# Attention with its output normalised in transposed form by way of DRAM, paired probability-value products and an earlier projection schedule

## The edit

The products of probabilities and values of two steps are issued back to back in every second step, and `prob` has four buffers for three. `ps_o` is no longer transposed on PE: ACT copies it to `o_sb` (two buffers), the sync engine's queue (SP) stores it to DRAM, and it is fetched back in the layout that the output projection reads. The denominators are fetched apart, inverted by DVE, sent through DRAM again to be spread over the partitions, and POOL multiplies (`join`). The jobs `out` and `sT` disappear, with their DVE and ACT parts; `wo` runs in steps 23 to 33 of the next batch. The next batch's projections move from steps 13 to 27 to steps 6 to 40, all but the second half of the queries to step 21 and earlier, and the layer norm moves from 13 to 35. The loads of query stacks wait for the scores that free their place, and no longer for the value products. Residual and normed rows are written in place in `rows`.

```diff
-OUT_STEPS = 2, 6
-ST_STEPS = 3, 5, 9, 11
-WO_STEPS = 4, 7, 10, 12
-XT_STEPS = 13, 15, 16, 17
-KV_STEPS = 19, 21
-VT_STEP = 22
-Q_STEPS = 23, 24, 25, 27
+XT_STEPS = 6, 7, 9, 11
+KV_STEPS = 13, 15
+VT_STEP = 21
+Q_STEPS = 17, 19, 36, 40
+WO_STEPS = 23, 26, 29, 33
...
-PART_STEPS = [22, 23, 25, 26, 27, 30]
+PART_STEPS = [15, 17, 19, 21, 38, 42]
+O_STEPS = 5, 13, 17, 25, 29, 37, 41, 49
+FETCH_STEPS = 27, 34, 42, 49
+RECIP_STEPS = 30, 37, 45, 52
+JOIN_STEPS = 33, 40, 48, 55
...
-LN_STEP = 13
-NORM_STEP = 18
-AMAX_STEP = 21
+LN_STEP = 35
+NORM_STEP = 38
+AMAX_STEP = 42
...
+            def store_o(b, i):
+                u, c = divmod(i, 2)
+                sp.wait_ge(o_read, b * 8 + i + 1)
+                sp.dma_start(o_scr[b, u, :, c * CHUNK:(c + 1) * CHUNK], o_sb[:, c]).then_inc(o_out[c], 16)
+
+            def fetch(b, i):
+                h, c = divmod(i, 2)
+                cols = slice(c * CHUNK, (c + 1) * CHUNK)
+                k = b * 4 + i
+                if k:
+                    sp.wait_ge(joined, k)
...
+                sp.wait_ge(o_out[c], (b * 4 + 2 * h + 2) * 16)
+                src = o_scr[b, 2 * h:2 * h + 2].rearrange("u (j r) n -> u j r n", r=VW)
+                sp.dma_start(denom[:, k % 2], src[:, :, DH, cols].rearrange("u j (b t) -> u j b t", t=NKV * 8)).then_inc(denom_in, 16)
+                sp.dma_start(sT[:, h, cols], src[:, :, 0:DH, cols]).then_inc(sT_in, 16)
+
+            def spread_inverse(b, i):
+                k = b * 4 + i
+                sp.wait_ge(inverted, k + 1)
+                sp.dma_start(inv_scr[b, i].rearrange("h (b t) -> (h b) t", t=NKV * 8), denom_inv[:, k % 2]).then_inc(inv_out, 16)
+                sp.wait_ge(inv_out, (k + 1) * 16)
+                sp.dma_start(spread[:, :], inv_scr[b, i].unsqueeze(1).broadcast_to([2 * NKV, DH, CHUNK])).then_inc(spread_in, 16)
...
+                        if n == PART_STEPS[3] + 2:
+                            store_parts(1, b + 1)
+                        if n == 2 * UNIT_STEPS:
+                            sp.wait_ge(scores, (b * STEPS + 2 * UNIT_STEPS) * NKV)
+                            load_q(0, b + 1)
...
-                elif kind == "out":
-
-                    pe.wait_ge(o_read, b * 8 + i + 1)
-                    for t in range(4):
-                        last = pe.transpose(bank_[:, t * P:(t + 1) * P], o_sb[:, t * P:(t + 1) * P], ident[:, :])
-                elif kind == "sT":
...
                         if slot == PV_SLOT:
-                            if n:
+                            if n and n % 2 == 0:
+                                times_v(b, par, n - 2)
                                 times_v(b, par, n - 1)
...
+            def invert(b, i):
+                k = b * 4 + i
+                dve.wait_ge(denom_in, (k + 1) * 16)
...
+                dve.reciprocal(denom_inv[:, k % 2], denom[:, k % 2]).then_inc(inverted, 1)
...
+            def join(b, i):
+                h, c = divmod(i, 2)
+                cols = slice(c * CHUNK, (c + 1) * CHUNK)
+                k = b * 4 + i
+                pool.wait_ge(sT_in, (k + 1) * 16)
+                pool.wait_ge(spread_in, (k + 1) * 16)
+                pool.tensor_tensor(sT[:, h, cols], sT[:, h, cols], spread[:, :], ALU.mult).then_inc(joined, 1)
```

More of the change, by code:

```diff
@@ L34 @@
 STEPS = UNITS * UNIT_STEPS
+PROBS = 4
+assert UNIT_STEPS % 2 == 0 and STEPS % PROBS == 0
 def step_of(n):
@@ L84 @@
 STEP_ROOM = 384
-PE_ROOM = {"xT": 60, "kv": 180, "q": 180, "vT": 60, "out": 60, "sT": 60, "wo": 180}
-DVE_ROOM = {"kv": 160, "q": 160, "out": 160, "wo": 400}
+PE_ROOM = {"xT": 60, "kv": 180, "q": 180, "vT": 60, "wo": 180}
+DVE_ROOM = {"kv": 160, "q": 160, "wo": 400}
 MAX_STEP = 8
-OUT_STEPS = 2, 6
-ST_STEPS = 3, 5, 9, 11
-WO_STEPS = 4, 7, 10, 12
-XT_STEPS = 13, 15, 16, 17
-KV_STEPS = 19, 21
-VT_STEP = 22
-Q_STEPS = 23, 24, 25, 27
+XT_STEPS = 6, 7, 9, 11
[3 more added lines that the diff above has]
+WO_STEPS = 23, 26, 29, 33
 JOBS = {}
@@ L108 @@
 for _u in range(UNITS):
-    put(_u * UNIT_STEPS + OUT_STEPS[1], "out", 2 * _u)
-    if _u:
-        put(_u * UNIT_STEPS + OUT_STEPS[0], "out", 2 * _u - 1)
     put(_u * UNIT_STEPS + MAX_STEP, "max", (_u + 1) % UNITS, 1 if _u == UNITS - 1 else 0)
-put(OUT_STEPS[0], "out", 2 * UNITS - 1, -1)
-for _i, _s in enumerate(ST_STEPS):
-    put(_s, "sT", _i, -1)
 for _i, _s in enumerate(WO_STEPS):
@@ L124, with due @@
     put(_s, "q", _i, 1)
-SUMSQ_STEP = 3
-RMS_STEP = 7
-SCALE_STEPS = [8, 9, 14, 16]
-PART_STEPS = [22, 23, 25, 26, 27, 30]
+SUMSQ_STEP = 0
+RMS_STEP = 4
+SCALE_STEPS = [5, 6, 9, 11]
+PART_STEPS = [15, 17, 19, 21, 38, 42]
[3 more added lines that the diff above has]
+JOIN_STEPS = 33, 40, 48, 55
+def due(steps, n, b, last):
+    for i, s in enumerate(steps):
+        if s == n:
+            return b, i
+        if s == n + STEPS and b:
+            return b - 1, i
+    return None
 FIRST_JOBS = [("xT", 0), ("xT", 1), ("xT", 2), ("xT", 3), ("kv", 0), ("kv", 1), ("q", 0), ("q", 1), ("vT", 0),
               ("q", 2), ("q", 3)]
-LAST_STEPS = 43, 44, 45, 46
-LAST_JOBS = ("sT", 0), ("wo", 0), ("sT", 1), ("wo", 1)
 W_LOADS = 6 * HALVES + 1
 BUILT, INITS = 3, 2
-LN_STEP = 13
-NORM_STEP = 18
-AMAX_STEP = 21
+LN_STEP = 35
+NORM_STEP = 38
+AMAX_STEP = 42
 LAST_MAX = max(JOBS)
 assert JOBS[LAST_MAX][0] == "max" and LAST_MAX + 2 < STEPS
-NJOB = {"xT": 4, "kv": 2, "q": 4, "vT": 1, "max": UNITS, "out": 2 * UNITS, "sT": 4, "wo": 4}
+NJOB = {"xT": 4, "kv": 2, "q": 4, "vT": 1, "max": UNITS, "wo": 4}
 def banks_at(n, first=False):
@@ L177, in jobs_of @@
                 found[n] = kind, i, b + of, of & 1
-        if last and n in LAST_STEPS:
-            assert n not in found
-            found[n] = *LAST_JOBS[LAST_STEPS.index(n)], b, 0
     return found
@@ L237, in attention_ffn @@
         masked = sb("masked", [P, 2, NKV, P], BF16)
-        prob = sb("prob", [P, 3, NKV, CHUNK])
+        prob = sb("prob", [P, PROBS, NKV, CHUNK])
         w8_sb = prob[:, 0].bitcast(I32).rearrange("p (h n) w -> p h (n w)", h=HALVES)
[L240 to L244, removed]
+        o_sb = sb("o_sb", [P, 2, CHUNK])
+        sT = sb("sT", [P, HALVES, SEQ])
+        denom = sb("denom", [P, 2, NKV * 8])
+        denom_inv = sb("denom_inv", [P, 2, NKV * 8])
+        spread = sb("spread", [P, CHUNK])
         stats = sb("stats", [P, TILES, 6])
@@ L264, in attention_ffn @@
         z_shift = [sb(f"z_shift{p}", [P, TILES]) for p in range(2)]
-        z = [s_sb, resid]
+        z = [prob[:, p].rearrange("p j (t d) -> p (j t) d", d=DM) for p in range(2)]
         ps_t = ctx.enter_context(nc.psum_tensor("ps_t", [P, RING, CHUNK], F32))
@@ L282, in attention_ffn @@
         scratch = nc.dram_tensor("scratch", [3, P, 3, SEQ], BF16).ap()
+        o_scr = nc.dram_tensor("o_scr", [NB, UNITS, P, SEQ], F32).ap()
+        inv_scr = nc.dram_tensor("inv_scr", [NB, 4, 2 * NKV, CHUNK], F32).ap()
         w_in = sem("w_in")
@@ L319, in attention_ffn @@
         o_read = sem("o_read")
-        denom = sem("denom")
+        o_out = [sem(f"o_out{c}") for c in range(2)]
+        sT_in = sem("sT_in")
+        denom_in = sem("denom_in")
+        inverted = sem("inverted")
+        inv_out = sem("inv_out")
+        spread_in = sem("spread_in")
+        joined = sem("joined")
         stats_done = sem("stats_done")
@@ L437, in _ @@
             load_max(0, 0)
-            def batch(b, par, prior, first, last):
[L441 to L460, removed]
+            def store_o(b, i):
+                u, c = divmod(i, 2)
+                sp.wait_ge(o_read, b * 8 + i + 1)
+                sp.dma_start(o_scr[b, u, :, c * CHUNK:(c + 1) * CHUNK], o_sb[:, c]).then_inc(o_out[c], 16)
@@ new lines, in fetch @@
+            def fetch(b, i):
[4 more added lines that the diff above has]
+                    sp.wait_ge(joined, k)
+                if b:
+                    sp.wait_ge(full["wo"], (b - 1) * 4 + 2 * c + 2)
+                sp.wait_ge(o_out[c], (b * 4 + 2 * h + 2) * 16)
+                src = o_scr[b, 2 * h:2 * h + 2].rearrange("u (j r) n -> u j r n", r=VW)
+                sp.dma_start(denom[:, k % 2], src[:, :, DH, cols].rearrange("u j (b t) -> u j b t", t=NKV * 8)).then_inc(denom_in, 16)
+                sp.dma_start(sT[:, h, cols], src[:, :, 0:DH, cols]).then_inc(sT_in, 16)
@@ new lines, in spread_inverse @@
+            def spread_inverse(b, i):
[4 more added lines that the diff above has]
+                sp.dma_start(spread[:, :], inv_scr[b, i].unsqueeze(1).broadcast_to([2 * NKV, DH, CHUNK])).then_inc(spread_in, 16)
+            def batch(b, par, prior, first, last):
+                for n in range(STEPS):
+                    if n == 0:
+                        if not first:
+                            sp.wait_ge(scores, b * STEPS * NKV)
+                        load_q(1, b)
+                    if at := due(O_STEPS, n, b, last):
+                        store_o(*at)
+                    if at := due(FETCH_STEPS, n, b, last):
+                        fetch(*at)
+                    if at := due(RECIP_STEPS, n, b, last):
```

(93 more changed lines are left out.)

## The computation

```python
xn = x * lax.rsqrt(mean(x * x, -1) + EPS) * norm_w
q, k, v = heads(xn @ w_q), heads(xn @ w_k), heads(xn @ w_v)      # 16, 4 and 4 heads of 16
q, k = q * rf, k * rf                                            # rf: a table by row and column
scores = where(causal, einsum('brknd,bkmd->brknm', q5, k) / 4, -inf)
s = einsum('brknm,bkmd->brknd', softmax(scores), v)              # q5: 4 x 4 x 1024 x 16
y = layernorm(x + (x + s @ w_o))
x_scale = max(abs(y).max() / 127, EPS)                           # over all 8 sequences
out = layernorm(y + (y + (clip(round(y / x_scale)) @ weight_int8.T) * x_scale * weight_scale.T + bias))
```

## The kernel as it stood

| | us |
|---|---|
| median of 3 executions | 1321.42 |
| lowest, highest | 1316.32, 1322.9 |
| the profiled execution: its own time | 1317.25 |
| its span in the profile | 1315.5 |
| PE busy in the span | 1151.6 (88%) |
| DVE busy | 1049.1 (80%) |
| ACT busy | 915.5 (70%) |
| POOL busy | 418.1 (32%) |

### Its profile

The page is one execution under the profiler, slowest core; times in us unless marked ns, Lnnn a source line. Parts: engine busy times, 40 slices in busy tenths (PEclk is TensorE's granted clock), DMA queues, the critical chain, the costliest instruction groups (busy, mean ns, idle before and its releaser), DMA issues.

```text
span 1315.5 us, 23418 instructions
## 1 busy us (share of the span) xinstructions
PE 1151.6 (88%) x7460; PEld 503.6 (38%) x7460; DVE 1049.1 (80%) x3829; ACT 915.5 (70%) x2138; POOL 418.1 (32%) x628
## 2 busy tenths in 40 slices
PE   5599979998999989998999899998999899985552
PEld 2123423543344334542354334433444344323441
DVE  5688769886988868887988698887888798933895
ACT  4057757785778758686778577876878576874785
POOL 2013522243222512352234322251235212111774
PEclk9579989998999989998999899998999899998676
DMA  3732642106030513024210503051302430000133
GB/s 109 147 50 65 182 81 35 17 10 101 26 51 1 96 39 50 2 44 91 37 15 14 96 27 50 1 102 34 50 2 62 74 43 8 2 2 0 37 108 112
DMA packets 44250, 68.23 MB, mean 52 GB/s; under 512 B 8672, under 2 KB 25824, under 8 KB 44128
## 3 DMA queue, kind: packets, MB, share of 16 engines
q1 hardware_dynamic: 44128, 66.74, 25.9%
HBM read 41.81 MB, written 24.12 MB: 50 GB/s over the span
## 4 chain that ended last, share of the span: by engine, by line
PE 57%; DMA 11%; DVE 10%; POOL 7%; issue 6%; ACT 6%; SPq 2%; POOLq 0%; ACTq 0%; DVEq 0%
PE ps_o L583 17%; PE ps_t L565 15%; PE ps_m L551 15%; DMA qst<-scratch 7%; DVE maxes L927 4%; PE ps_j L527 4%; ACT prob L749 3%; DMA scratch<-parts 3%; DVE masked L933 2%; PE ps_j L494 2%; POOL rest L1100 2%; POOL parts L1106 2%; PE ps_j L514 2%; POOL prob L1144 1%; SPq L404 1%
## 5 line engine op out<-in xcount | busy, mean ns | idle before, releaser
L749 ACT ACTIVATE prob<-ps_t 128x512 f32<-128x512 f32 (+3 forms) x1536 | 686.3, 496 | 300.0 <-PE ps_t L565 297.8
L927 DVE TENSOR_REDUCE maxes<-ps_m 128x1 f32<-128x512 f32 (+3 forms) x1152 | 627.7, 568 | 80.2 <-PE ps_m L551 74.2
L551 PE MATMUL ps_m<-kst,qst 96*128 96x512 bf16 (+3 forms) x1536 | 459.1, 340 | 69.5 <-DMA qst<-scratch 63.0
L565 PE MATMUL ps_t<-qst,kst 99*128 99x512 bf16 (+3 forms) x1536 | 486.3, 333 | 3.3 <-DMA qst<-max_rows 1.5
L1144 POOL TENSOR_SCALAR_AFFINE_SELECT prob<-prob 128x512 f32<-128x512 f32 x256 | 162.6, 635 | 640.0 <-ACT prob L749 640.0
L583 PE MATMUL ps_o<-prob,vst 128*32 128x512 f32 (+3 forms) x3072 | 333.8, 507 | 3.8 <-ACT o_sb L758 2.5
L933 DVE CUSTOM_DVE_ANT_0 masked<-ps_m,causal 128x128 bf16<-128x128 f32 x1024 | 266.3, 282 | 73.9 <-PE ps_m L551 72.6
L551 PEld LDWEIGHTS ps_m<-kst,qst 96*128 96x128 bf16 x1536 | 143.2, 99 | 331.0 <-issue 138.4
L565 PEld LDWEIGHTS ps_t<-qst,kst 99*128 99x128 bf16 x1536 | 149.1, 99 | 190.0 <-ACT prob L749 117.9
L583 PEld LDWEIGHTS ps_o<-prob,vst 128*32 128x32 f32 x3072 | 62.1, 109 | 130.0 <-issue 78.5
L933 DVE DVE_READ_ACCUMULATOR2_ANT maxes<- 128x1 f32 x1024 | 85.0, 83 | 0.0
(11 more groups left out here) (124 smaller groups left out, 893.7 us busy)
## 6 DMA issues: line engine op xcount, KB each, us to landing
qst<-scratch SPq DMA_DIRECT2D x90, 256.0 KB, 8.3
scratch<-parts SPq DMA_DIRECT2D x15, 768.0 KB, 3.4
rows<-in_L_attn_x_dram SPq DMA_DIRECT2D x8, 1024.0 KB, 8.5
kst<-scratch SPq DMA_DIRECT2D x48, 128.0 KB, 4.2
out_dram<-s_sb SPq DMA_DIRECT2D x4, 1024.0 KB, 4.5
out_dram<-resid SPq DMA_DIRECT2D x4, 1024.0 KB, 4.5
scratch<-parts SPq DMA_DIRECT2D x10, 384.0 KB, 3.5
qst<-scratch SPq DMA_DIRECT2D x12, 128.0 KB, 5.8
```

Of the source, the lines that this page charges most:

```text
L551: last = pe.matmul(ps_m[:, g, n * length:(n + 1) * length], qst[u // 2][0:KROWS, NKV * (u % 2) + j, qt * P:(qt + 1) * P], kst[par][0:KROWS ...
L565: pe.matmul(ps_t[:, i % RING, q0:CHUNK], kst[par][:, head, kt * P:(kt + 1) * P], qst[u // 2][:, NKV * (u % 2) + head, c * CHUNK + q0:(c + ...
L749: act.activation(prob[:, n % 3, head, q0:CHUNK], ps_t[:, i % RING, q0:CHUNK], ACT.Exp, scale=DH ** -0.5).then_inc(exped, 1)
L927: last = dve.tensor_reduce(table[:, :, 1 if diag else 0:(1 if diag else 0) + 1], view[:, :, 0:free_keys], AX.X, ALU.max)
```

## Measured

The edit cost 7.7% of the run time.

The changed kernel takes 1421.72 us (median of 4, 1418.8 to 1425.53) where the kernel before takes 1321.84: a ratio of 1.0766, 95% interval 1.0727 to 1.0806. It is 100 us slower; 1245 us were forecast.

What follows compares the result with a forecast made beforehand. The prediction took TensorE to set the pace of the attention stage, busy 134.68 of 142 us per batch. Its sum was 1321 - 95 - 5 + 10 + 14 = 1245 us, range 1205 to 1292.

Steps and rivals of the forecast that it cites:

- The queue's blocking and the pairing give back 2 us per batch, 14 in all: Inside batches: maxima's loads wait behind inverses' round trips, and 2 us of value products starve other engines; 14 us lost.
- the strongest way to the other side: Sync queue: blocking waits delay the maxima in every unit, 3 us 32 times, 96 us more, 1341 us; slower given 0.10.
- 13.5 us leave TensorE's path per batch, 95 us in seven batches and 5 in the last: TensorE in attention: transposes, the query wait and switches into paired products save 13.5 us per batch, about 5 in the last.
- the removed jobs: TensorE in each batch: eight output and four second transposes go, each group 0.44 us in the chain, 5.3 us saved.
- Pairing saves 0.08 us in each of 24 switches, 2 us per batch: Value products on TensorE: that mode is entered 24 times fewer per batch, some 0.08 us each, 2 us saved.
- The 6.2 us wait for query stacks vanishes: TensorE between batches: half the queries are ready some six steps earlier, so their load starts sooner and 6.2 us go.
- The end grows by 10 us: After the last step: store, fetch, store of inverses and spread follow one another, then join and products; 10 us more.
- VectorE at 114 us of 129 leaves little slack: VectorE in each batch: busy 114 us of some 129, so little room to catch up; no separate cost in the sum.

## Afterwards

### Why the prediction was wrong

The main cause of the 100 us is the order of one queue. Before the first scores of each unit (4 of the 16 heads, a quarter of a batch) TensorE needs three 8 KB transfers with the row maxima, the maxima's loads. The sync engine issues every DMA in program order, and the change puts blocking waits (a fetch that waits for the output projection, the inverses' round trip) ahead of two of the four maxima's loads of a batch. The maxima lay ready some 5 us before their loads went out, PE waited 55.9 us in all, and at the lower clock afterwards it lost more. Holding back those 15 loads in the otherwise untouched kernel before shows that this is enough for most of it: that cost 78 us (1402.28), and a steady batch (one of the six between the first and the last) went from 142.4 to 153.6 us. The changed kernel has 153.8, which is in part chance, since it no longer has the wait for query stacks and has other costs. Undoing it took two steps. With only the maxima's loads put ahead in the changed kernel, 39 us came back (1382.73) and a second wait on the same queue came out: the batch's last output store, issued behind 1.5 MB of loads, took 13 us to land. With the batch's fourth output round trip also ten steps later, 76 us were back (1345.71). With the value products unpaired as well, 107 us were back (1314.74), within half a per cent of the kernel before.

Point by point:

- *The queue's blocking and the pairing give back 2 us per batch, 14 in all.* This is the first step that failed: the two cost 107 us. The queue cost the steady batch about 11 us (153.8 to 142.9 with both repairs of the order), and pairing 4.4 more (142.9 to 138.5). The mechanism was named, and as the strongest way to the other side priced at 96 us (1341 in all), but as 3 us in each of 32 loads: it was two loads per batch, at some 5 us each (78 us for 15 loads in the run that delayed them in the kernel before).
- *13.5 us leave TensorE's path per batch, 95 us in seven batches and 5 in the last.* This is the second step that failed, and nearly as much of the miss: with the order repaired and the products unpaired, the first seven batches together are 13 us shorter than in the kernel before, and the last is 0.1 us longer. A median steady batch is 138.5 us for 142.4. In one such batch TensorE was busy for 131.63 us and idle for 7.7, where it had been 134.93 and 7.6: the removed jobs (5.3 us forecast) took 3.3 us off its busy time, and other idle time took the place of the vanished wait for query stacks (6.5 us in that batch). In that batch the weight loads, which go ahead of each product, waited 20.8 us for ACT before score products where it had been 12.7, and 22.7 us for DVE before the maxima's products where it had been 13.5 (some of it beside running products). TensorE passes its results to ACT and DVE through rings of three buffers each, so they hold it up as well; part of the growth is in the last unit of the batch, 6 us longer with the jobs moved into it. Which of the moved jobs does that was not tried, and this part of the cause stays open.
- *Pairing saves 0.08 us in each of 24 switches, 2 us per batch.* The sign was wrong. Unpairing the products alone in the repaired kernel gave 31 us (1345.71 to 1314.74). In all, ACT waited 336.6 us for score products with pairs and 291.8 without, DVE 157.5 and 126.0, and TensorE itself 42.1 us for ACT and 16.2. That fits the forecast's own reason, some 2 us of value products in a row that leave the other engines short of work; and in the last step of a batch, where 2.4 of the 4.4 us lie, the granted clock fell with pairs in four of the six steady batches, and without them in none. The two were not taken apart.
- *The 6.2 us wait for query stacks vanishes.* Right: after the first batch no such wait is left, and with it went the low clock of the third unit (0.92 to 0.99).
- *The end grows by 10 us.* Right: 11.3 us.
- *VectorE at 114 us of 129 leaves little slack.* Right, and more than the batch's mean tells. Its busy time was as forecast, 114.88 us, in a batch that took 153.4. But late in the last unit it was busy for 12.33 of 12.40 us, and the inverse that one of the late maxima's loads had to wait for came only when VectorE reached it in its order. The forecast put no price on this.

Of the sum, the term for the end held. The other two did not: 14 us of loss were 107, and 100 us of gain were 13.

### What to carry to other kernels

Before a blocking wait is put into an in-order queue, list what stands behind it and when that is wanted: a small transfer that gates the next stage goes out first, and round trips wait behind it. Work and waits taken from one engine are worth their size only as far as the engines that share short rings of buffers with it keep up (here 100 us on paper were 13), so price the waits of the new schedule before the work that it drops. When a repair gives less than its wait, look for a second wait that the first one hid.

### What the runs showed of the hardware

A 256 KB store whose median was 2.1 us to landing took 13 us when issued 4 us after the issue of 1.5 MB of loads on the same queue had begun. The Trainium skill, "DMA: Bandwidth & Descriptors", section "Queues, rings and completion order", says that on each DMA engine the descriptors of a queue are consumed in ring order; the trace agrees with that. The 16 DMA engines were also busy with those loads, so the queue alone is not shown as the reason, and it was not tried on a second queue.

45.6 us of PE waits, put into the kernel before, cost 78 us. After such waits, of some 3 to 4 us each, granted clocks of 0.89 (changed kernel) and 0.95 (the run that delayed the loads) are seen over a whole unit, and product starts 0.40 to 0.43 us apart for 0.23. In the kernel with the order repaired and the products paired, the granted clock was 0.50 from 792.7 to 796.1 us though no wait of TensorE just before was longer than 0.7 us; unpaired, that batch had 1.00 throughout.
